# A decoder kernel: rows of q and k placed by DMA in the 16-dim attentions, and the ternary feed-forward joined into one block

## The diff under test

In softmax_heads SyncE's queue moves the rows of high and low parts into qs and ks by DMA, twelve a pair, and four more fill the spare rows; the selecting products and ScalarE's copies go. The row scores read 48 rows a head, the transposed scores 50. The sums and the inverses are moved by transposes. L1_ffn becomes one block: the mean is taken off h before the transposes, 1/std is applied to the output, the gain is applied when the transposed chunk is split, and the offsets, which ternary projects once, come in as a bias of x. SEMS goes from 36 to 48, and the packed weights of L1_ffn get 256 columns "bo".

```diff
@@ -561,8 +561,11 @@
     lag, steps = 2, NT
     tiles = 2 * NT
     ring = (0, 1, 2)
-    outputs = 2 * PAIRS
     halves = [slice(j * STACK, (j + 1) * STACK) for j in range(2)]
+    def used(half, spare):
+        return slice(half.start, half.start + SPARE + spare)
     if jobs is None:
         def jobs(j, c):
             return chunk_terms(*((W["wk"], ksrc) if j else (W["wq"], qsrc)), c), None
@@ -601,7 +604,7 @@
         with net.block() as (block, sem):
             product_done, value_done, high_done, low_done = sem("product"), sem("value"), sem("high"), sem("low")
             cos_done, sin_done, zeroed = sem("times cosine"), sem("times sine"), sem("zeroed")
-            placed, stacked = sem("parts in place"), sem("stacked q or k copied")
+            stacked, spare_done = [sem("rows of a pair's q and k in place") for _ in range(PAIRS)], sem("spare rows filled")
             v_done, v_copied = sem("values product"), sem("values copied")
             cleared, scores_done = sem("spread zeroed"), sem("a tile's scores, both heads")
             row_read = sem("a turn's bank read: maximum taken, or -max put into q")
@@ -616,6 +619,29 @@
             @block.sync
             def _(sp):
+                def spare_rows():
+                    for is_k, to in enumerate((qs, ks)):
+                        rows = 2 if is_k else HD
+                        for half in halves:
+                            sp.dma_start(to[half.start + SPARE:half.start + SPARE + rows, :, :].bitcast(F32).rearrange("r p (i n) -> r (p i) n", n=P),
+                                         (net.ones if is_k else net.causal)[0:rows, 0:P].unsqueeze(1).broadcast_to([rows, PAIRS * T // P, P]))                              .then_inc(spare_done, 16)
+                def stack(p):
+                    for is_k, to in enumerate((qs, ks)):
+                        src = 2 * (p // 4) + is_k
+                        for place, parts in enumerate((high, high, low) if is_k else (high, low, high)):
+                            if parts is high:
+                                sp.wait_ge(high_done, src + 1)
+                            else:
+                                sp.wait_ge(low_done, src + 1)
+                            for j, half in enumerate(halves):
+                                at, row = (2 * (p % 4) + j) * HD, half.start + place * HD
+                                sp.dma_start(to[row:row + HD, p, :].bitcast(F32), parts[at:at + HD, src, :].bitcast(F32)).then_inc(stacked[p], 16)
+                stack(0)
+                spare_rows()
+                for p in range(1, PAIRS):
+                    stack(p)
                 fetch(start, sp)
                 wait_weights(norm, sp)
@@ -634,20 +660,6 @@
             @block.tensor
             def _(pe):
-                def stack(p):
-                    for is_k in range(2):
-                        m, src = 2 * p + is_k, 2 * (p // 4) + is_k
-                        pe.wait_ge(high_done, src + 1)
-                        pe.wait_ge(low_done, max(src, min(m, 3)) + 1)
-                        if m >= 4:
-                            pe.wait_ge(stacked, m - 3)
-                        elif rope:
-                            pe.wait_ge(sin_done, len(table))
-                        for part, parts in enumerate((high, low)):
-                            mm = pe.matmul(net.psum[:, 3 + m % 4, :], net.select[:, 4 * (2 * is_k + part) + p % 4, :], parts[:, src, :],
-                                           start=part == 0, stop=part == 1)
-                        mm.then_inc(placed, 1)
-
                 def values(t):
                     if t:
                         pe.wait_ge(v_copied, t)
@@ -659,13 +671,13 @@
                 def row_scores(p, qt):
                     if qt == 0:
-                        pe.wait_ge(stacked, 2 * p + 2)
+                        pe.wait_ge(stacked[p], 16 * 12)
                     s = slot(p, 2 * qt)
                     if s + 1 >= len(ring):
                         pe.wait_ge(row_read, s + 2 - len(ring))
                     w = (qt + 1) * P if causal else T
                     for j, half in enumerate(halves):
-                        mm = pe.matmul(net.psum[:, bank_of(s + j), 0:w], qs[half, p, qt * P:(qt + 1) * P], ks[half, p, 0:w],
+                        mm = pe.matmul(net.psum[:, bank_of(s + j), 0:w], qs[used(half, 0), p, qt * P:(qt + 1) * P], ks[used(half, 0), p, 0:w],
                                        start=True, stop=not causal)
                     if causal:
                         for i in range(2):
@@ -689,11 +701,13 @@
                         pe.wait_ge(row_read, put_slot(p) + 1)
                     if n >= 2:
                         pe.wait_ge(probs_done, n - 1)
-                    else:
-                        pe.wait_ge(stacked, outputs)
+                    elif n == 0:
+                        pe.wait_ge(spare_done, 16 * 4)
+                        pe.wait_ge(high_done, len(table))
+                        pe.wait_ge(low_done, len(table))
                     lo = kt * P if causal else 0
                     for j, half in enumerate(halves):
-                        mm = pe.matmul(net.psum[:, 3 + 2 * (n % 2) + j, lo:T], ks[half, p, kt * P:(kt + 1) * P], qs[half, p, lo:T],
+                        mm = pe.matmul(net.psum[:, 3 + 2 * (n % 2) + j, lo:T], ks[used(half, 2), p, kt * P:(kt + 1) * P], qs[used(half, 2), p, lo:T],
                                        start=True, stop=not causal)
                     if causal:
                         for i in range(2):
@@ -724,15 +738,13 @@
                     else:
                         pe.wait_ge(row_read, turns)
                     for t in range(NT):
-                        mm = pe.matmul(net.psum[:, 0, 4 * t:4 * t + 4], o[:, g, t * P:(t + 1) * P], net.gather[:, 0:PITCH:8],
-                                       start=True, stop=True)
+                        mm = pe.transpose(net.psum[:, 0, t * P:(t + 1) * P], o[:, g, t * P:(t + 1) * P], net.ident)
                     mm.then_inc(totals_done, 1)
                 def spread_inverse(g):
                     pe.wait_ge(widened, g + 1)
                     for t in range(NT):
-                        mm = pe.matmul(net.psum[:, 0, t * P:(t + 1) * P], wide_inverse[:, t, :, :].rearrange("p h d -> p (h d)"),
-                                       net.ident, start=True, stop=True)
+                        mm = pe.transpose(net.psum[:, 0, t * P:(t + 1) * P], wide_inverse[:, t, :, :].rearrange("p h d -> p (h d)"), net.ident)
                     mm.then_inc(spread_done, 1)
                 def project(g):
@@ -751,19 +763,12 @@
                         for where, lhsT, rhs, start, stop, turn in group or ():
                             mm = pe.matmul(net.psum[:, job_bank(n, which), :], lhsT, rhs, start=start, stop=stop)
                     mm.then_inc(product_done, 1)
-                stack(0)
-                stack(1)
                 for p in range(PAIRS + lag):
                     for i in range(steps):
                         if p < PAIRS:
                             row_scores(p, i)
-                        if p < 2:
-                            if i % 2 == 0:
-                                stack(2 + 3 * p + i // 2)
-                            else:
-                                values(2 * p + i // 2)
-                            if i == 3:
-                                stack(4 + 3 * p)
+                        if p < 2 and i % 2:
+                            values(2 * p + i // 2)
                         if p >= lag:
                             n = (p - lag) * steps + i
                             col_scores(n)
@@ -811,7 +816,10 @@
                     dve.tensor_tensor(both[:, :, :, SPARE + 1], m, both[:, :, :, SPARE], ALU.subtract).then_inc(split_done, 1)
                 def put(p):
+                    if p == 0:
+                        dve.wait_ge(spare_done, 16 * 4)
                     dve.wait_ge(turned_done, p + 1)
+                    dve.wait_ge(stacked[p], 16 * 12)
                     dve.tensor_tensor(qs[:, p, :], qs[:, p, :].bitcast(F32), net.psum[:, bank_of(put_slot(p)), :],
                                       ALU.add).then_inc(row_read, 1)
@@ -833,7 +841,7 @@
                 put(PAIRS - 1)
                 for g in range(GROUPS):
                     dve.wait_ge(totals_done, g + 1)
-                    dve.reciprocal(inverse[:, g % 2, :, :], net.psum[:, 0, 0:NT * 4].rearrange("p (t h) -> p t h", t=NT)).then_inc(inverse_done, 1)
+                    dve.reciprocal(inverse[:, g % 2, :, :], net.psum[:, 0, :].rearrange("p (t h d) -> p t h d", t=NT, d=PITCH)[:, :, :, HD]).then_inc(inverse_done, 1)
                     dve.wait_ge(inverse_done, g + 1)
                     dve.tensor_copy(wide_inverse[:, :, :, :].rearrange("p t h d -> p (t h) d"),
                                     inverse[:, g % 2, :, :].rearrange("p t h -> p (t h)").unsqueeze(2).broadcast_to([P, NT * 4, PITCH]))\
@@ -849,13 +857,6 @@
```

(192 more changed lines are left out.)

1 line of the change is left out of this document (removed), and 1 row of the table WIDTHS.

## The computation

```python
sim = einsum('bhid,bhjd->bhij', q, k)          # 16 heads, 16 dimensions each
e = exp(sim - max(sim))
out = einsum('bhij,bhjd->bhid', e, v) / sum(e)
...
h = einsum('btd,hd->bth', x, absmean(W_fc))    # weights in -1, 0, 1
h = gelu(h, approximate=False)
h = layernorm(h, ln_w, ln_b)
return einsum('bth,dh->btd', h, absmean(W_proj))
```

## Where the time went without the edit

| | |
|---|---|
| median of three runs | 3905.13 us (3898.87 to 3908.4) |
| profiled execution | 3904.32 us, its span 3902.7 us |
| busy share of the span | PE 83%, PEld 54%, DVE 50%, ACT 32%, POOL 10% |
| one L1_ffn, from its first DMA issue to that of the next sublayer | 407.59 to 455.95 us |
| first 16-dim attention, from its first DMA issue to that of the next sublayer | 88.29 to 190.51 us |
| the same for the next 16-dim attention (causal) | 271.69 to 370.29 us |
| first low part of q there is done | 91.65 us |
| selecting products (line 647) | 384 in all, 175.0 us busy |
| copies of the placed rows (line 857) | 192 in all, 122.9 us busy |
| row maxima (line 799) | 768 in all, 391.6 us busy |

### One profiled run, no edit

How to read it: one execution, slowest core, us unless ns; L and a number is a source line. 1 busy time by engine, 2 the same in 40 slices (tenths; PEclk the granted TensorE clock), 3 DMA queues, 4 the chain that set the end, 5 groups by cost and what they waited for, 6 DMA issues and landing times. The chain is left out here.

```text
span 3902.7 us, 48749 instructions
## 1 busy us (share of the span) xinstructions
PE 3237.0 (83%) x18369; PEld 2105.7 (54%) x18369; DVE 1934.9 (50%) x4653; ACT 1235.7 (32%) x2331; POOL 405.2 (10%) x405
## 2 busy tenths in 40 slices
PE   4898799779879878987978897897695889888888
PEld 2475555446554545656444565654693455555555
DVE  3664555466455556635546654563113434343343
ACT  1523235242224433321534242152232214232132
POOL 1010101110010101001110101101102010010100
PEclk9999899889989988999989898997897898998899
DMA  4000100200010010011011001102772110202011
GB/s 174 20 15 23 69 12 1 94 14 14 23 70 11 30 65 14 14 41 51 12 43 53 14 15 41 62 1 84 269 298 99 56 45 1 92 9 89 12 47 51
DMA packets 53209, 209.27 MB, mean 54 GB/s; under 512 B 4976, under 2 KB 37616, under 8 KB 41328
## 3 DMA queue, kind: packets, MB, share of 16 engines
q1 hardware_dynamic: 48128, 198.85, 13.5%
q0 software_dynamic: 1536, 4.20, 0.3%
q10 hardware_dynamic: 3312, 3.02, 0.2%
HBM read 186.89 MB, written 19.16 MB: 53 GB/s over the span
## 5 line engine op out<-in xcount | busy, mean ns | idle before, releaser
L799 DVE TENSOR_REDUCE nmax<-psum 128x1 f32<-128x512 f32 (+3 forms) x768 | 391.6, 551 | 162.0 <-PE psum L673 129.3
L324 POOL TENSOR_TENSOR rstd<-rstd,consts 128x1 f32<-128x1 f32 x160 | 94.4, 597 | 2017.9 <-DVE rstd L285 2017.9
L891 ACT ACTIVATE probs_odd<-psum 128x1024 f32<-128x1024 f32 x192 | 155.6, 810 | 260.7 <-PE psum L701 185.2
L108 PE MATMUL psum<-select 128*128 128x512 f32 x520 | 189.2, 479 | 51.1 <-PEq L120 51.1
L668 PE MATMUL psum<-ks,qs 64*128 64x512 f32 (+3 forms) x768 | 173.9, 447 | 62.6 <-DVE nmax L799 60.9
L1838 ACT ACTIVATE exps<-exps,nmax 128x512 f32<-128x512 f32 x256 | 183.3, 717 | 71.5 <-DVE nmax L1784 71.0
L346 ACT ACTIVATE xc<-psum 128x256 f32<-128x256 f32 x144 | 55.3, 384 | 459.0 <-PE psum L331 458.9
L1784 DVE CUSTOM_DVE_ANT_0 exps<-psum,mrows 128x512 f32<-128x512 f32 x256 | 166.1, 689 | 67.8 <-PE psum L1731 64.7
L891 ACT ACTIVATE probs_even<-psum 128x1024 f32<-128x1024 f32 x192 | 153.6, 811 | 107.6 <-PE psum L701 72.2
L668 PEld LDWEIGHTS psum<-ks,qs 64*128 64x128 f32 x768 | 75.1, 188 | 202.5 <-DVE nmax L799 122.2
L696 PE MATMUL psum<-qs,ks 64*128 64x512 f32 (+3 forms) x768 | 162.6, 415 | 6.8 <-ACT ks L857 5.9
(11 more groups left out here) (405 smaller groups left out, 6776.9 us busy)
## 6 DMA issues: line engine op xcount, KB each, us to landing
arena<-in_w SPq DMA_DIRECT2D x23, 1028.0 KB, 5.0
arena<-in_w SPq DMA_DIRECT2D x23, 1024.0 KB, 5.4
arena<-in_pack_L_ffn SPq DMA_DIRECT2D x4, 5184.5 KB, 15.0
arena<-in_pack_L_xattn SPq DMA_DIRECT2D x4, 4744.0 KB, 15.2
arena<-in_pack_L_ffn SPq DMA_DIRECT2D x4, 4120.0 KB, 12.7
arena<-in_pack_L_attn SPq DMA_DIRECT2D x5, 2432.0 KB, 8.8
arena<-in_pack_L_attn SPq DMA_DIRECT2D x9, 1280.0 KB, 5.5
arena<-ternary SPq DMA_DIRECT2D x4, 2056.0 KB, 7.8
```

The costliest lines, as they stand in the source:

```text
L108: pe.matmul(self.psum[:, bank, :], self.select[:, 0, :], self.select[:, 0:BANK // P, :], start=True, stop=True)
L799: dve.tensor_reduce(nmax[:, p, qt, n % 2:n % 2 + 1], net.psum[:, bank_of(s), 0:w], AX.X, ALU.max, negate=True).then_inc(row_read, 1)
L891: act.activation(probs(n)[:, :, lo:T], net.psum[:, first:first + 2, lo:T], ACT.Exp, scale=scale).then_inc(probs_done, 1)
```

## Forecast, written ahead of the run

The prediction took L1_ffn as bound by its barriers and the attention's selecting products as mostly hidden behind the row maxima, TensorE limiting its tail. Sum: 3905 - 56 + 4 - 15 = about 3838 us, range 3800 to 3892.

## Timing with the edit

Change in run time: +3.0%.

The changed kernel takes 4024.12 us (median of four runs, 4015.25 to 4027.61) against 3904.63 us before (four runs, 3898.87 to 3908.4): a ratio of 1.0304, 95% interval 1.0283 to 1.0325. It is slower by 119.5 us. The prediction was 3838 us.

What follows compares the result with a forecast made beforehand.

Steps and rivals of the forecast that it cites:

- The queue issues one DMA per 0.45 us, 5.4 us a pair, beside 6 to 6.7 us for the maxima, so it keeps up.: 16-dim attention: twelve row-placing DMAs a pair on one queue take 5.4 us, within the maxima's 6 to 6.7, after the start.
- The first scores come 0.6 us later, the second pair 1 to 3 us.: Opening of each 16-dim attention: first scores move by about 0.6 us, the second pair by 1 to 3 us.
- L1_ffn, as one block without the barriers that kept TensorE idle, gains 14 us, four times.: L1_ffn: one block overlaps its work, so the 48 us stage becomes about 34; four times, minus 56 us.
- Transposes in place of products save about 0.1 us of weight load on each of 32, 3 us, in the attention's tail.: 16-dim attention's tail: loads of 141 ns replace 214 and 225 ns, saving 3 us per run.
- The projected offsets cost 4 us.: Preparing the projected offsets for L1_ffn adds some 4 us, once.
- The way to end slower that the prediction named: 16-dim attentions: DMAs cost 0.7 us each, a pair 8.4, each attention loses about 15; about 4020 us; slower: 0.11.

## Afterwards

### Why the prediction was wrong

The forecast was about 3838 us, 3800 to 3892 us; the kernel went from 3904.63 to 4024.12 us. The main cause: in each of the twelve 16-dim attentions 100 small DMAs go through SyncE's one queue, and each of the 96 that place rows holds it for about 0.63 us. Twelve a pair are 7.6 us, where before a pair passed in 7.0 us in the first attention and 6.2 in the second, a causal one (from one addition of the maxima into q to the next); after the change a pair passes in 8.2 and 8.3 us. So TensorE waits for rows: 243.5 us of its weight loads' idle time before the score products end with a DMA. With only the placing by selecting products put back the kernel took 3781.09 us, 0.9673 of the time before, where the whole change took 1.0304: the DMAs cost 6.3%, 246 us, and the rest of the change saved 3.3%.

- *The queue issues one DMA per 0.45 us, 5.4 us a pair, beside 6 to 6.7 us for the maxima, so it keeps up.* This step failed. The 0.45 us was read from the first loads from memory at the kernel's start; the next loads of the same list, 0.54 to 0.64 us apart, already had nearly the price that came. The DMAs of 16 rows from one place on the chip to another took 0.63 us each, and a pair came in 7.6 us. The margin was 10 to 20%, and the price was taken from the quickest rows of another kind of DMA. The price goes with the number of DMAs: with each split into two of 8 rows, the kernel took 4814.78 us, and one DMA 0.67 us. With six DMAs a pair instead of twelve, q's alone, 3.8 us a pair, it took 3816.09 us.
- *The first scores come 0.6 us later, the second pair 1 to 3 us.* This failed as well, and it is about half of the lateness. The first scores came 2.4 us later in the first attention, counted from the attention's first product, and the second pair's first maximum 10.9 us later. The last addition into q was 19.3 us late there and 23.6 us in the second attention; 11.8 and 11.5 us of that were lost before the first addition, the rest at 1.1 and 1.7 us a pair. A 7.6 us issue and the spare rows stand in the second pair's way: two DMAs for q's spare rows and two for k's, with pieces of 512 bytes, and the first two of the second pair took 8.9 us where six others take 3.8. The prediction counted these four at the same 0.45 us as the others. Filled by VectorE and GpSimd instead, the spare rows were worth 2.1% (3942.83 us).
- *L1_ffn, as one block without the barriers that kept TensorE idle, gains 14 us, four times.* Right: 16.1 us (48.4 to 32.3). Of TensorE's idle 10.87 us before the transposes 1.63 are left, and the 6.57 us before the output products are gone.
- *Transposes in place of products save about 0.1 us of weight load on each of 32, 3 us, in the attention's tail.* Right in kind, too small: with the placing by products put back, the first attention took 96.6 us and the second 91.6, against 102.2 and 98.6 before, so 5.6 and 7.0 us. The prediction counted quicker loads only; there are also half as many, and the loads of both steps fell from 109.1 to 40.5 us, 5.7 us per attention. The granted clock in the first attention's tail also rose, from 0.90 to 1.00; how much of the gain goes with that is not shown.
- *The projected offsets cost 4 us.* 6.5 us.
- *The way to end slower that the prediction named*, 0.7 us a DMA and 4020 us, was the right mechanism with nearly the right price. That it also met the time is luck: it put the loss at 15 us per attention, 180 us, where the DMAs cost 20.5 us, 246 us; and it took off gains of 67 us, where the rest of the change saved 3.3%, about 128 us. The two errors cancel. It was given 11%; a comparison of 5.4 with 6 us, on a price from another kind of transfer, deserved more.

The slower clock was a suspect of its own, since it stood at 0.50 in the attention's opening where the kernel before had 1.00. With idle products in the two waits it was 0.87 and the kernel took 4027.54 us, the same. Whether the clock of 0.74 in the later stretch (0.96 before) adds to the loss stays open; with q's rows alone by DMA it was 0.80 from 110 to 160 us, and that kernel is only 35 us slower than the one with all products back. The products over 48 and 50 rows are no suspect: two of 512 columns take 0.50 us together at the full clock, as with 64 rows.

### What to carry to other kernels

Before small products are replaced by DMAs, count the DMAs and multiply by the issue time of a DMA of the same kind, on one queue, and compare that with the pace of the engine that consumes them; here the bytes said little. If a margin of 10% decides, time one such DMA first, or halve the count: here k by products (with k's spare rows) and q by DMA gave back 85% of the loss. Look at what stands in the queue ahead of the second consumer, too: half or more of the lateness in the two attentions looked at arose before the first addition of the maxima. A second queue gained nothing here because its engine's own work stood behind the issues in its list.

### What the runs showed of the hardware

- A DMA of 32 KB from one place on the chip to another held SyncE's queue for 0.63 us, one of 16 KB for 0.67 us; the first loads of 0.8 to 2 MB at the kernel's start followed each other at 0.45 to 0.48 us, the next at 0.54 to 0.64. The time from issue to landing of the 32 KB DMAs had a median of 2.0 us (1.9 to 4.5); the rows of a pair came at the pace of the issues, 7.6 us for twelve.
- With k's DMAs on ScalarE's queue and q's on SyncE's, both issued in parallel, but ScalarE's 48 issues (and the copies of v between them) lasted from 103.50 us on and its exponentials, behind them in its list, started only at 144.81 us; the kernel took 4088.93 us. The Trainium skill, "DMA: Bandwidth & Descriptors", section "Issuing engines are not separate DMA queues", says that initiating DMAs on several engines only saves the sequencer's time to initiate them, "which is usually small relative to the DMA itself". The first half agrees with the trace; the second doesn't hold here, with 0.63 us of issue beside 2.0 us from issue to landing, and twelve issues, one after another, that add up to 7.6 us.
- In the same run, while SyncE's DMAs with 512-byte pieces were being issued, four of ScalarE's DMAs took 7.49 us to issue, against about 2.5 us otherwise; in the second attention it was 7.51 us. That the one queue's small pieces hold up the other's issue is the likely reading; no run took them away from beside it.
